# A two-layer decoder on one core: the first cross-attention re-tiled into 64-row score pairs, and layer normalisation in another instruction

### What is the reference?

```python
x = x + attn0(layernorm(x))                       # 16 heads of 64
x = x + xattn0(layernorm(x), ctx, ctx, mask)      # 16 heads of 8, 120 keys a sequence, masked
x = x + moe0(layernorm(x))
x = x + attn1(layernorm(x))
x = x + xattn1(ctx, ctx, layernorm(x))            # one head
x = x + moe1(layernorm(x))
# xattn0
q, k, v = heads(x @ Wq + bq), heads(ctx @ Wk + bk), heads(ctx @ Wv + bv)
s = where(mask, -1e15, q k^T / sqrt(8));  out = softmax(s) v @ Wo + bo
```

### Which lines change?

- `normalise` uses `scalar_tensor_tensor` with the inverse deviation as a broadcast tensor operand, in place of `tensor_scalar` with two per-row scalars; all 80 normalisations use it.
- In both self-attentions the second query projection of the next batch stands ahead of the value product of the previous one.
- The scores of a batch are four tiles of four heads, computed as two pairs: the two tiles of a pair use the upper and the lower 64 rows, so that the key matrix is half as wide (960 columns in place of 1920). A batch has two slots, and the scores have four PSUM banks.
- Both first batches are normalised, transposed and projected in the tail of the self-attention before, and every later one two batches ahead.
- Placing the values, spreading the inverses and writing the high part of `W1` go from ScalarE to GpSimd.

```diff
 def normalise(v, m, k, b, dst):
-    return v.tensor_scalar(dst, m.X[:, bass.ds(b * D, D)], m.mean[:, bass.ds(b, 1)], m.rstd[:, bass.ds(b, 1)],
-                           ALU.subtract, ALU.mult)
+    return v.scalar_tensor_tensor(dst, m.X[:, bass.ds(b * D, D)], m.mean[:, bass.ds(b, 1)],
+                                  m.rstd[:, bass.ds(b, 1)].to_broadcast([128, D]), ALU.subtract, ALU.mult)
...
             transpose_tokens(b + 2, p)
+        if not known_last(b):
+            project(b + 1, 1 - p, "q", 1)
         if not known_first(b):
             values(b - 1, 1 - p, 1)
         if not known_last(b):
-            project(b + 1, 1 - p, "q", 1)
             project(b + 1, 1 - p, "v", 0)
...
     transpose_probs(B - 1, 1)
     if layer == 0:
+        cross0_tokens_tensor(pe, m, 0, 0)
+        cross0_tokens_tensor(pe, m, 1, 1)
         context_values_tensor(pe, m, range(4, 6))
     values(B - 1, 1, 1)
     if layer == 0:
+        cross0_project_tensor(pe, m, 0, 0)
+        cross0_project_tensor(pe, m, 1, 1)
...
 def cross0_tensor(pe, m):
+    def scores(b, p, v):
+        if v == 0:
             pe.wait_ge(s["q_ready"], b + 1)
             pe.wait_ge(s["kblk_ready"], b + 1)
+        need(pe, s["exp_done"], QUAD * b + 2 * v - 2)
+        mask = m.maskb[:, bass.ds(b * KL, KL)].unsqueeze(1).to_broadcast([128, QUAD, KL])
+        for g in (2 * v, 2 * v + 1):
+            pe.matmul(t.S[g][:, 0:QK].rearrange("p (j k) -> p j k", j=QUAD), m.identb[:, :], mask, start=True, stop=False)
+        for i, (query, key) in enumerate(((1, 0), (0, 1), (0, 0))):
+            for g in (2 * v, 2 * v + 1):
+                rows, cols = slice(64 * (g % 2), 64 * (g % 2) + 64), slice(QK * v, QK * (v + 1))
+                ins = pe.matmul(t.S[g][:, 0:QK], t.qT[p][query][rows, :], t.Kblk[p][key][rows, cols],
+                                start=False, stop=(i == 2))
...
+    def values(b, p, v):
+        pe.wait_ge(s["probsT_ready"], QUAD * b + 2 * v + 2)
...
     def slots(b, p):
+        scores(b, p, 0)
+        if not (isinstance(b, int) and b + 2 >= B):
+            cross0_tokens_tensor(pe, m, b + 2, p)
+        if not known_first(b):
+            transpose_probs(b - 1, 1)
+        if not (isinstance(b, int) and b < 2):
+            output(b - 2)
+        if not known_first(b):
+            values(b - 1, 1 - p, 0)
+        scores(b, p, 1)
+        if not known_first(b):
+            transpose_inverse(b - 1)
+        transpose_probs(b, 0)
+        if not (isinstance(b, int) and b + 2 >= B):
+            cross0_project_tensor(pe, m, b + 2, p)
+        if not known_first(b):
+            values(b - 1, 1 - p, 1)
...
 def cross0_scalar(act, m):
     def slots(b, p):
+        exps(b, p, 0)
+        if not (isinstance(b, int) and b + 2 >= B):
+            cross0_xT_scalar(act, m, b + 2, p)
+        exps(b, p, 1)
+        exps(b, p, 2)
+        if not known_first(b):
+            take_inverse(b - 1)
+        exps(b, p, 3)
+        if not (isinstance(b, int) and b + 2 >= B):
+            cross0_q_scalar(act, m, b + 2, p)
...
 def cross0_vector(v, m):
     def slots(b, p):
+        if not (isinstance(b, int) and b + 2 >= B):
+            cross0_tokens_vector(v, m, b + 2, p)
+        if not (isinstance(b, int) and b < 2):
+            divide(b - 2)
+        maxima(b, 0)
+        maxima(b, 1)
+        if not known_first(b):
+            take_probsT(b - 1, 2)
+            take_probsT(b - 1, 3)
+            inverses(b - 1, 1 - p)
+        if not (isinstance(b, int) and b < 2):
+            take_output(b - 2)
+        maxima(b, 2)
+        maxima(b, 3)
+        take_probsT(b, 0)
+        take_probsT(b, 1)
...
+        if not (isinstance(b, int) and b + 2 >= B):
+            cross0_q_vector(v, m, b + 2, p)
...
 def cross0_pool(po, m, a):
     def block(b, p):
         for part, keys in zip(t.Kblk[p], (m.KT0hi, m.KT0lo)):
+            ins = po.tensor_tensor(part.rearrange("p (j k) -> p j k", j=2 * QUAD),
+                                   keys[:, bass.ds(b * KL, KL)].unsqueeze(1).to_broadcast([128, 2 * QUAD, KL]),
+                                   m.halfmask.unsqueeze(2).to_broadcast([128, 2 * QUAD, KL]), ALU.mult)
...
+    def place_values(b, p):
+        need(po, s["av_done"], 2 * (b - 1))
+        for g in range(QUAD):
...
+            ins = po.tensor_copy(own, heads)
+        ins.then_inc(s["vblk_ready"], 1)
+
+    def w1_split(b):
+        piece = w1_piece(b)
+        split_high(po, m, m.w["W1"][:, piece], m.W1hi[:, piece])
+        po.wait_ge(m.split_hi, W1_SPLIT + b + 1)
+        split_low(po, m, m.w["W1"][:, piece], m.W1hi[:, piece], m.W1lo[:, piece])
+
+    def slots(b, p):
+        place_values(b, p)
+        if not known_first(b):
+            if not known_last(b):
+                po.wait_ge(s["scores_ready"], QUAD * b)
+                block(b + 1, 1 - p)
+            spread_inverse(b - 1)
+        w1_split(b)
```

More of the change, by code:

```diff
@@ L566, in att_scalar @@
     for_batches(act, slots)
+    if layer == 0:
+        cross0_xT_scalar(act, m, 0, 0)
+        cross0_xT_scalar(act, m, 1, 1)
+        loaded(act, m, "x0")
+        cross0_q_scalar(act, m, 0, 0)
+        cross0_q_scalar(act, m, 1, 1)
 def att_vector(v, m, layer):
@@ L675, in att_vector @@
     if layer == 0:
+        loaded(v, m, "x0")
+        scale_bias(v, m, "x0bq", XHD)
+        cross0_tokens_vector(v, m, 0, 0)
+        cross0_tokens_vector(v, m, 1, 1)
         context_values_vector(v, m, range(0, 4))
@@ L682, in att_vector @@
     if layer == 0:
+        cross0_q_vector(v, m, 0, 0)
+        cross0_q_vector(v, m, 1, 1)
         context_values_vector(v, m, range(6, B // 2))
@@ L731 @@
            "inv_done", "inv_ready", "invT_in_psum", "invT_ready", "oT_ready", "out_done", "res_done"]
+QUAD = 4
+QK = QUAD * KL
+QUADS = [0, 2, 1, 3]
 def cr_tiles(m):
@@ L736, in cr_tiles @@
     ar = m.arena
-    t.Kblk = [(m.Kblk_parts[:, H * KL * p:H * KL * (p + 1)], m.Kblk_parts[:, H * KL * (2 + p):H * KL * (3 + p)])
+    t.P = [ar[:, 512 * g:512 * g + QK] for g in range(QUAD)]
+    t.PT = [ar[:, 2048 + 512 * g:2560 + 512 * g] for g in range(QUAD)]
+    t.Kblk = [(m.Kblk_parts[:, 4 * QK * p:4 * QK * p + 2 * QK], m.Kblk_parts[:, 4 * QK * p + 2 * QK:4 * QK * (p + 1)])
               for p in range(2)]
-    t.P = [ar[:, 7680 + 512 * u:7680 + 512 * u + HU * KL] for u in range(U)]
-    t.PT = [ar[:, 9728:10240], ar[:, 10240:10752]]
@@ L741, in cr_tiles @@
     t.qT = [(m.q_parts[:, i * T:(i + 1) * T], m.q_parts[:, (2 + i) * T:(3 + i) * T]) for i in range(2)]
-    t.invT, t.oT = ar[:, 11264:11392], ar[:, 11392:11520]
-    t.Vblk = [ar[0:KL, 11520 + 512 * p:12032 + 512 * p] for p in range(2)]
+    t.q = [ar[:, 8704 + T * p:8704 + T * (p + 1)] for p in range(2)]
+    t.invT, t.oT, t.spread = (ar[:, 8960 + T * i:8960 + T * (i + 1)] for i in range(3))
+    t.Vblk = [ar[0:KL, 10752 + 512 * p:11264 + 512 * p] for p in range(2)]
     t.total = [m.small[:, 0:16], m.small[:, 16:32]]
@@ L745, in cr_tiles @@
     t.inverse = m.small[:, 32:48]
-    t.spread = ar[:, 14464:14592]
-    t.negmax = [m.small[:, 48 + 4 * u:52 + 4 * u] for u in range(U)]
-    t.q = [ar[:, 14592 + T * p:14592 + T * (p + 1)] for p in range(2)]
+    t.negmax = [m.small[:, 48 + 4 * g:52 + 4 * g] for g in range(QUAD)]
     t.xn = [m.xn[:, 0:D], m.xn[:, D:2 * D]]
-    t.xT = m.XTs[:, 0:T]
-    t.O = [m.OV, m.PJ[1]]
-    return t
+    t.xT = [m.XTs[:, 0:T], m.XTs[:, T:2 * T]]
+    t.S = [m.S[0], m.S[1], m.PJ[0], m.PJ[1]]
+    return t
@@ new lines, in first_bank, with cross0_tokens_tensor @@
+def first_bank(m, b):
+    return m.S[b] if isinstance(b, int) and b < 2 else m.MX
+def cross0_tokens_tensor(pe, m, b, p):
+    s, t = m.cr, cr_tiles(m)
+    pe.wait_ge(s["xn_ready"], b + 1)
+    if isinstance(b, int) and b < 2:
+        pe.wait_ge(m.att[0]["exp_done"], U * B)
+    else:
+        if isinstance(b, int) and b == 2:
+            pe.wait_ge(m.att[0]["res_done"], B)
+        pe.wait_ge(s["q_high"], b)
+    pe.transpose(first_bank(m, b)[:, 0:T], t.xn[p], m.ident).then_inc(s["xT_in_psum"], 1)
@@ L755, in cross0_tensor, with cross0_project_tensor @@
+def cross0_project_tensor(pe, m, b, p):
+    s, t = m.cr, cr_tiles(m)
+    if known_first(b):
+        loaded(pe, m, "x0")
+    pe.wait_ge(s["xT_ready"], b + 1)
+    if not (isinstance(b, int) and b < 3):
+        pe.wait_ge(s["invT_ready"], b - 2)
+    pe.matmul(first_bank(m, b)[:, 0:T], m.w["x0Wq"][:, :], t.xT[p], start=True, stop=True).then_inc(s["q_proj"], 1)
 def cross0_tensor(pe, m):
     s, t = m.cr, cr_tiles(m)
[L758 to L769, removed]
+    def scores(b, p, v):
+        if v == 0:
             pe.wait_ge(s["q_ready"], b + 1)
             pe.wait_ge(s["kblk_ready"], b + 1)
[L772 to L790, removed]
-            pe.wait_ge(s["vblk_ready"], b + 1)
[L792 to L795, removed]
+        need(pe, s["exp_done"], QUAD * b + 2 * v - 2)
@@ new lines, in scores @@
+        mask = m.maskb[:, bass.ds(b * KL, KL)].unsqueeze(1).to_broadcast([128, QUAD, KL])
```

(203 more changed lines are left out.)

### Where does the old version spend its time?

One profiled execution on the slowest core, in us unless ns is written; L12 is line 12 of the kernel. 1 busy time (PEld: TensorE's weight loads), 2 busy tenths in 40 slices (PEclk: granted clock), 3 DMA queues, 4 the chain that ended last, 5 costly groups with the idle time before them and its releaser, 6 DMA issues.

```text
span 1081.2 us, 28451 instructions
## 1 busy us (share of the span) xinstructions
PE 992.3 (92%) x10050; PEld 843.9 (78%) x10050; DVE 641.1 (59%) x1682; ACT 574.9 (53%) x2310; POOL 322.9 (30%) x231
## 2 busy tenths in 40 slices
PE   4999999987888898799999998899999997977998
PEld 3888888865666666599899998788888886756997
DVE  4677777776688886655611122566666665665443
ACT  2655666542777776444444443566655554543443
POOL 1323322236677784300000000232222335102232
PEclk9999999999899998599999999999999998959999
DMA  6222222232200000000000000000000001000000
GB/s 221 78 77 71 64 78 78 78 125 119 79 1 0 0 0 1 1 1 1 1 2 1 1 1 1 1 2 0 0 0 0 0 1 67 1 0 1 10 10 20
DMA packets 40031, 32.16 MB, mean 30 GB/s; under 512 B 34450, under 2 KB 35748, under 8 KB 39332
## 3 DMA queue, kind: packets, MB, share of 16 engines
q1 hardware_dynamic: 39364, 27.49, 8.0%
q0 software_dynamic: 608, 3.88, 1.0%
HBM read 21.92 MB, written 9.44 MB: 29 GB/s over the span
## 4 chain that ended last, share of the span: by engine, by line
PE 76%; DVE 10%; ACT 6%; issue 5%; POOL 1%; DMA 1%; DVEq 0%; ACTq 0%; SPq 0%; POOLq 0%
PE PJ L1398 11%; PE S L392 6%; PE PJ L372 6%; PE MX L435 5%; PE TP L404 4%; PE PJ L378 3%; PE OV L426 3%; PE OV L423 3%; ACT arena L499 3%; PE S L80 3%; PE OV L1633 3%; PE S L82 3%; PE S L81 3%; PE TP L80 2%; PE PJ L80 2%
## 5 line engine op out<-in xcount | busy, mean ns | idle before, releaser
L499 ACT ACTIVATE arena<-S,small 128x128 f32<-128x128 f32 x512 | 181.4, 380 | 84.7 <-DVE small L585 84.7
L694 POOL TENSOR_TENSOR arena<-arena,small 128x512 f32<-128x512 f32 x128 | 133.3, 1042 | 309.5 <-DVE small L591 309.5
L585 DVE TENSOR_REDUCE small<-S 128x4 f32<-128x512 f32 x128 | 82.5, 686 | 84.5 <-PE S L392 84.5
L1398 PEld LDWEIGHTS PJ<-W,arena 128*128 128x128 f32 x1024 | 122.7, 192 | 4.9 <-ACT arena L1465 0.2
L1398 PE MATMUL PJ<-W,arena 128*128 128x128 f32 x1024 | 123.1, 275 | 0.0
L499 ACT ACTIVATION_READ_ACCUMULATOR arena<-S,small 128x1 f32 x512 | 112.2, 219 | 0.0
L232 POOL TENSOR_TENSOR rstd<-st,consts 128x12 f32<-128x12 f32 (+1 forms) x12 | 19.8, 1651 | 300.5 <-DVE st L224 300.5
L862 ACT ACTIVATE arena<-S,small 128x120 f32<-128x120 f32 x256 | 89.8, 378 | 34.0 <-DVE small L935 34.0
L1465 ACT ACTIVATE arena<-S,b1T 128x512 f32<-128x512 f32 x64 | 43.9, 690 | 92.6 <-PE S L82 92.3
L1496 DVE SCALAR_TENSOR_TENSOR X<-PJ,arena,X 128x128 f32 (+1 forms) x96 | 27.0, 344 | 111.1 <-PE PJ L1398 111.1
L597 DVE COPY arena<-TP 128x512 f32<-128x512 f32 x128 | 86.9, 679 | 0.2 <-PE TP L404 0.2
(11 more groups left out here) (278 smaller groups left out, 2244.9 us busy)
## 6 DMA issues: line engine op xcount, KB each, us to landing
v_scratch<-arena SPq DMA_DIRECT2D x16, 512.0 KB, 2.6
arena<-v_scratch SPq DMA_DIRECT2D x16, 512.0 KB, 4.1
W<-in_W SPq DMA_DIRECT2D x2, 2048.0 KB, 10.2
wqkv<-in_wqkv POOLq DMA_DIRECT2D x1, 1536.0 KB, 6.9
W<-in_w13T POOLq DMA_DIRECT2D x1, 1152.0 KB, 5.3
X<-in_x SPq DMA_DIRECT2D x1, 1024.0 KB, 5.1
out<-X SPq DMA_DIRECT2D x4, 256.0 KB, 2.2
ctxT<-in_ctxT SPq DMA_DIRECT2D x1, 960.0 KB, 10.4
```

The source lines that it names most:

```text
L499: ins = act.activation(t.P[u][:, j * 128:(j + 1) * 128], m.S[u % 2][:, j * 128:(j + 1) * 128], ACT.Exp, bias=t.negmax[u][:, j:j + 1], accu ...
L585: v.tensor_reduce(t.negmax[u], m.S[u % 2][:, :].rearrange("p (j k) -> p j k", j=HU), AX.X, ALU.max, negate=True).then_inc(s["negmax_ready" ...
L694: po.tensor_tensor(P, P, t.inverse[u].unsqueeze(2).to_broadcast([128, HU, 128]), ALU.mult)\
L1398: ins = pe.matmul(m.PJ[e % 2][:, i * D:(i + 1) * D], H[:, c * GT + i * T:c * GT + (i + 1) * T], m.w["W2"][:, (e * C0 + c) * D:(e * C0 + c ...
```

### How fast was the old version?

| | value |
|---|---|
| time, median of 3 runs | 1083.77 us (1081.38 to 1083.96) |
| time of the profiled execution | 1083.1 us, span 1081.2 us |
| busy in the span | TensorE 992.3 us (92%), VectorE 641.1 us (59%), ScalarE 574.9 us (53%), GpSimd 322.9 us (30%) |
| mean granted TensorE clock | 0.962 |
| first cross-attention in the trace | first scores at 271.3 us, last row sums after 421 us |

### What happened to the run time?

New time over old: 1.0564, so slower.

The changed kernel takes 1144.62 us (median), against 1083.87 us for the kernel before in the same runs: ratio 1.0564 (95% interval 1.0542 to 1.0586), 61 us slower. One of its four executions, at 1164.67 us and a lower granted clock, was in a slower state and is left out of the ratio. The profiled execution took 1144.64 us, with a span of 1142.8 us. TensorE is busy 1013.7 us, VectorE 658.5, ScalarE 553.5 and GpSimd 292.6; the mean granted TensorE clock fell from 0.962 to 0.924.

A forecast was written before the change was run, and what follows sets the result against it. A loop through GpSimd (5.0 us) and TensorE (2.7 us) was to bound the first cross-attention: 7.9 us a batch with handovers, 1.8 less, about 27 us over 15 batches, plus some 4 us from earlier tokens: 1053 us, range 1039 to 1068.

The forecast's parts named there:

- The step that failed first: First cross-attention, VectorE: the new normalisation takes some 0.35 us instead of 2.11, so 1.75 us a batch leave VectorE.
- The second step: First cross-attention: a loop of 7.7 us a batch through GpSimd and TensorE is the new bound, 7.9 us with handovers.
- GpSimd's own steps: First cross-attention, per batch: 1.0 us for the values, 3.6 for the key blocks, 0.4 for the inverses, 5.0 us together.
- The 2.7 us: First cross-attention: from TensorE's transpose of the inverses through the value product to the next placing of values, some 2.7 us.
- The sum of ScalarE's work: First cross-attention: ScalarE, without its copies, goes from 7.6 to about 6.3 us a batch.
- The tokens of the first two batches: Start of the first cross-attention: the earlier tokens take some 4 us off.
- The query projection: Self-attentions: the moved query projections were put at nothing.
- The way to slower that was named: First cross-attention: GpSimd's 6.3 us, TensorE's 2.7 and 1.3 of handovers in series, 10.3 us a batch, about 1088 us; slower 0.05.

### Why was the prediction wrong?

The forecast was 1053 us, 31 us faster; measured were 1144.62 us, 61 us slower. The main cause: the first cross-attention runs as one serial loop of 15.7 us a batch (9.73 before) through VectorE, ScalarE and TensorE, and on that loop two VectorE operations wait for GpSimd, which builds the next batch's block matrix of keys at that moment (two operations of 1.8 us, the key block, or block). They take 1.91 and 1.87 us in place of 0.29 and 0.34. With the block moved behind GpSimd's spread of the softmax inverses, and nothing else, the kernel took 1090.17 us: 54 of the 61 us are gone.

- The step that failed first was the claim that the new normalisation would take 0.35 us, since another VectorE operation with two SBUF operands (the subtraction that gives the low part of the queries, "low queries" here) took 0.28 us "beside the same GpSimd work". It was read from a mean over the stage, without looking at when the operation ran. Timeline of the kernel before:

```profile
332.72 3.40 POOL L1010 TENSOR_TENSOR Kblk_parts<-KT0lo,consts 128x1920 fp32r<-128x1920 f32 x1
...
333.91 2.28 DVE L239 TENSOR_SCALAR xn<-X,mean,rstd 128x128 f32 x1
...
336.07 0.73 POOL L163 TENSOR_TENSOR W1lo<-W,W1hi  x1
...
337.28 0.28 DVE L949 TENSOR_TENSOR q_parts<-arena,q_parts 128x128 fp32r<-128x128 f32 x1
...
339.10 3.40 POOL L1010 TENSOR_TENSOR Kblk_parts<-KT0hi,consts 128x1920 fp32r<-128x1920 f32 x1 [2.30 <-ACT W1hi L922]
```

  GpSimd was idle from 336.80 to 339.10, and the low queries ran at 337.28. The row was no evidence on two engines side by side. The old normalisation, which did run beside the block there, took 2.28 us. In the changed kernel the block starts as the low queries do, and both they and the normalisation wait: 1.91 and 1.87 us. With the old form of the normalisation put back alone the kernel took 1143.43 us: the form is not what matters, the time at which GpSimd works is.

- The second step was the loop itself. I forecast a loop of 7.7 us through GpSimd and TensorE: 5.0 us of GpSimd's work, then 2.7 us from the inverses to the next placing of values; measured are 15.7 us. GpSimd's own steps were sized well (0.65 us for the values against 1.0, 3.6 for the block as forecast, 0.29 for the inverses against 0.4). The 2.7 us, for which no row was given, measured 7.8 to 8.3 us, and a wait of 2.9 to 3.4 us for VectorE's reciprocals, which the forecast put at nothing, stands between the block and the inverses. Timeline of the kernel after, GpSimd from one placing of values (L1050) to the next; the brackets hold its waits:

```profile
379.63 0.65 POOL L1050 COPY arena<-V 120x32 f32<-120x32 f32 x4 [7.17 <-PE OV L837]
...
387.24 0.29 POOL L1041 COPY arena<-small 128x128 f32<-128x128 f32 x1 [3.41 <-DVE small L979]
...
395.35 0.66 POOL L1050 COPY arena<-V 120x32 f32<-120x32 f32 x4 [6.67 <-PE OV L837]
```

  The loop that binds closes elsewhere: queries, low queries, normalisation, maxima, exponentials, token copy, output (which waits for the copy, because both use one PSUM bank), second scores, exponentials, queries. With the second pair of scores issued right behind the first, and nothing else, the kernel took 1096.36 us; with that and the moved block 1073.86 us, 0.8% faster than before the change. Even then the stage takes 154.8 us against 151.5 before, and the gain lies in its earlier start and in the stages behind it. The sum of ScalarE's work was right (6.3 us a batch forecast, 6.5 measured), but the order of each engine's work decided. What the shared bank costs by itself was not tried.

- A third term was missing: TensorE's granted clock, 0.67 to 0.78 a batch in this stage against 1.00 before. TensorE's steps on the loop ran at 0.50 and took 4.95 us. With 15 extra products a batch whose results are never used, put into TensorE's waits, the clock was 1.00, the same steps took 2.84 us and the kernel 1119.02 us. The low clock goes with the serial loop, and costs 26 us of the 61; these overlap with the 54 above, since the moved block also raised the clock to 0.91.

- The tokens of the first two batches, prepared in the self-attention before, brought 4.6 us at the start of the stage (4 forecast). The query projection, moved ahead in both self-attentions, was put at nothing and was not quite that: a batch of the second self-attention takes 13.75 us against 13.97, some 3.5 us over 16 batches. That this comes from that edit was not tried alone.

- The way to slower that was named (GpSimd's whole work in series, 10.3 us a batch, 1088 us) had the wrong path and too small a size: GpSimd is busy for only 5.6 us of the 15.7.

### What carries over to other kernels?

Before an operation is moved to GpSimd or put at another point of its order, list the VectorE operations on SBUF tensors that will run at that moment, and look in a trace which of them wait; a mean duration says nothing on this, two rows of the timeline do. When slots are made coarser, follow one batch through every engine's order and every shared PSUM bank and add up that loop; sums of each engine's work bound it only from below. A serial loop can cost more than its steps at full clock say: here TensorE's five steps took 4.95 us at a granted clock of 0.50 and 2.84 us at 1.00.

### What was not expected of the hardware?

A VectorE operation with two SBUF operands of 128x128 took 0.29 us alone and up to 1.91 us beside a GpSimd operation of 1.79 us, ending 0.15 us after it; the GpSimd operation itself was not longer (1.79 us alone, 1.79 and 1.83 us with VectorE waiting). The old normalisation, with one tensor operand and two per-row scalars, took 1.80 us there too. Not every VectorE operation waits: with the block moved, the residual sum, which takes its second operand from PSUM, took 0.29 us beside the block, as it does alone. Adding 15 idle products a batch to the changed kernel made it 26 us faster, because they raised the granted clock from about 0.7 to 1.00.
